# An audio-tower kernel: rope applied ahead of the q/k norm, products split between GpSimd and VectorE, one transpose where two were summed

## What was changed

Rope is applied to the raw q and k. ScalarE copies the product `ps_qk` to SBUF (`qk_copied`); GpSimd multiplies the copy with the cosines; VectorE multiplies `ps_qk` with the sines into a PSUM bank of its own (`ps_rot`), adds the cosine product there, and the norm's factor is applied last, out of that bank. TensorE then transposes one tile, `qk_n`, in place of two. The squares are still taken of the raw q and k. GpSimd adds the pair sums itself (`pooled_frames`), so that TensorE transposes one pooled tile. The order of the jobs on all engines and the assignment of the PSUM banks are new, and the last stage lies six steps behind the first.

```diff
-MIN_AHEAD, MAX_AHEAD = -5, 3
+MIN_AHEAD, MAX_AHEAD = -6, 3
...
-        ps_qk = banks[:, 0, :]
-        ps_v = banks[:, 1, 0:D]
-        ps_attn = banks[:, 1, 0:D]
-        ps_scores = banks[:, 2:2 + R, 0:C * A * T].rearrange("p r (c a t) -> p r c a t", c=C, a=A)
...
+        ps_v = banks[:, 2, 0:D]
+        ps_qk = banks[:, 5, :]
+        ps_qkT = banks[:, 4, :].rearrange("p (c t) -> p c t", c=2 * C)
+        ps_scores = banks[:, 3:3 + R, 0:C * A * T].rearrange("p r (c a t) -> p r c a t", c=C, a=A)
+        ps_attn = banks[:, 2, 0:D]
+        ps_rot = banks[:, 0, :]
...
@@ GpSimd @@
+            def pooled_frames(n, m):
+                back(pool, pT_mm, n, m, PAIR)
+                pool.wait_ge(pair_ok, n + 1)
+                nc.gpsimd.tensor_tensor(pooled[:, m % PAIR], pair_sum[:, m % PAIR, 0:D], pair_sum[:, m % PAIR, D:2 * D],
+                                        ALU.add).then_inc(pooled_ok, 1)
-            def rope_sine(n, m):
-                back(pool, qkT_mm, n, m, PAIR)
-                pool.wait_ge(qk_n_ok, n + 1)
-                for a in range(2):
...
             def rope_cosine(n, m):
...
+                back(pool, rot_ok, n, m, PAIR)
+                pool.wait_ge(qk_ok, n + 1)
...
-                    qk_n[:, m % PAIR].rearrange("p (h d) -> p h d", d=HD),
+                    qk[:, m % PAIR].rearrange("p (h d) -> p h d", d=HD),
...
             def order(at):
                 at(0, pair_frames)
+                at(-2, h_inverse_std)
+                at(0, pooled_frames)
                 at(-1, freq_sums)
-                at(-1, h_inverse_std)
+                at(-6, g_inverse_std)
+                at(-2, residual)
                 at(-5, residual1)
-                at(-5, g_inverse_std)
-                at(-2, rope_sine)
-                at(-2, rope_cosine)
-                at(-1, residual)
+                at(-1, rope_cosine)
...
@@ ScalarE @@
             def squares(n, m):
-                act.wait_ge(qk_mm, n + 1)
+                act.wait_ge(qk_ok, n + 1)
...
+            def qk_copied(n, m):
+                back(act, cos_ok, n, m, PAIR)
+                act.wait_ge(qk_mm, n + 1)
+                nc.scalar.activation(qk[:, m % PAIR], ps_qk, ACT.Copy).then_inc(qk_ok, 1)
...
@@ VectorE @@
+            def rope_sine(n, m):
...
+                back(dve, qk_n_ok, n, m, 1)
+                dve.wait_ge(sq_ok, n + 1)
+                for a in range(2):
+                    half = slice(a * HD // 2, (a + 1) * HD // 2)
+                    other = slice((1 - a) * HD // 2, (2 - a) * HD // 2)
+                    last = nc.vector.tensor_tensor(
+                        ps_rot.rearrange("p (h d) -> p h d", d=HD)[:, :, half],
+                        ps_qk.rearrange("p (h d) -> p h d", d=HD)[:, :, other],
+                        rope_sin[:, half].unsqueeze(1).to_broadcast([P, 2 * H, HD // 2]), ALU.mult)
+                last.then_inc(sin_ok, 1)
+
+            def rotated(n, m):
+                dve.wait_ge(sin_ok, n + 1)
+                dve.wait_ge(cos_ok, n + 1)
+                nc.vector.tensor_tensor(ps_rot, ps_rot, by_cos[:, m % PAIR], ALU.add).then_inc(rot_ok, 1)
+
             def normalised(n, m):
+                dve.wait_ge(rot_ok, n + 1)
                 dve.wait_ge(ss_rs_ok, n + 1)
-                back(dve, cos_ok, n, m, PAIR)
-                back(dve, sin_ok, n, m, PAIR)
+                back(dve, qkT_mm, n, m, PAIR)
                 nc.vector.tensor_tensor(
-                    qk_n[:, m % PAIR].rearrange("p (h d) -> p h d", d=HD), ps_qk.rearrange("p (h d) -> p h d", d=HD),
+                    qk_n[:, m % PAIR].rearrange("p (h d) -> p h d", d=HD), ps_rot.rearrange("p (h d) -> p h d", d=HD),
...
             def order(at):
+                at(-5, attn_added)
+                at(-2, norm_newton)
+                at(-3, den_inverse)
+                at(-3, attn_normalised)
+                at(-2, norm_inverse)
                 at(-5, g_statistics)
-                at(-5, h1T_low)
-                at(-5, g_moments)
-                at(-5, g_variance)
+                at(-2, normalised)
+                at(-6, g_variance)
+                at(-4, attn_low)
+                at(-6, mixed)
...
+                at(-1, rope_sine)
...
+                at(-1, rotated)
+                at(-1, square_sums)
...
@@ TensorE @@
             def pooled_transposed(n, m):
...
-                pe.wait_ge(pair_ok, n + 1)
-                back(pe, h_ok, n, m, 1)
-                transpose_sum(ps_pT, (pair_sum[:, m % PAIR, 0:D], pair_sum[:, m % PAIR, D:2 * D]), C).then_inc(pT_mm, 1)
+                back(pe, ss_rs_ok, n, m, 2)
+                pe.wait_ge(pooled_ok, n + 1)
+                transpose(ps_pT, pooled[:, m % PAIR], C).then_inc(pT_mm, 1)
...
             def qk_transposed(n, m):
...
-                pe.wait_ge(cos_ok, n + 1)
-                pe.wait_ge(sin_ok, n + 1)
-                transpose_sum(ps_qkT, (by_cos[:, m % PAIR], by_sin[:, m % PAIR]), 2 * C).then_inc(qkT_mm, 1)
+                back(pe, o_n_ok, n, m, 1)
+                pe.wait_ge(qk_n_ok, n + 1)
+                transpose(ps_qkT, qk_n[:, m % PAIR], 2 * C).then_inc(qkT_mm, 1)
...
             def order(at):
+                at(-1, qk_product)
+                at(-2, half_1_product)
+                at(-6, mix_product)
+                at(0, pooled_transposed)
+                at(-2, qk_transposed)
                 at(-5, h1_transposed)
-                at(-3, scores)
-                at(0, pooled_transposed)
-                at(-1, v_product)
-                at(-5, mix_product)
+                at(-2, v_product)
                 at(0, embedding)
-                at(-4, attn_transposed)
-                at(-3, attended)
+                at(-2, scores)
+                at(-4, attn_projection)
+                at(-3, attn_transposed)
                 at(0, h_transposed)
                 at(-1, half_0_product)
                 at(-2, mixing)
-                at(-4, attn_projection)
-                at(-2, qk_transposed)
-                at(0, qk_product)
-                at(-1, half_1_product)
+                at(-2, attended)
```

More of the change, by code:

```diff
@@ L52, in audio_tower @@
         banks = ctx.enter_context(nc.psum_tensor("banks", [P, 8, 512], F32))
-        ps_qk = banks[:, 0, :]
-        ps_v = banks[:, 1, 0:D]
-        ps_attn = banks[:, 1, 0:D]
-        ps_scores = banks[:, 2:2 + R, 0:C * A * T].rearrange("p r (c a t) -> p r c a t", c=C, a=A)
-        ps_r0_sq, ps_nu = banks[:, 2, 0:2 * H], banks[:, 2, 2 * H:4 * H]
+        ps_pT = banks[:, 1, 0:D].rearrange("p (c t) -> p c t", c=C)
+        ps_h = banks[:, 1, 0:D]
+        ps_hT = banks[:, 1, 0:D].rearrange("p (c t) -> p c t", c=C)
+        ps_v = banks[:, 2, 0:D]
+        ps_r0_sq, ps_nu = banks[:, 1, 0:2 * H], banks[:, 1, 2 * H:4 * H]
+        ps_qk = banks[:, 5, :]
+        ps_qkT = banks[:, 4, :].rearrange("p (c t) -> p c t", c=2 * C)
+        ps_scores = banks[:, 3:3 + R, 0:C * A * T].rearrange("p r (c a t) -> p r c a t", c=C, a=A)
         ps_av = banks[:, 3:3 + S, 0:H // 2 * (HD + 1)].rearrange("p q (i d) -> p q i d", d=HD + 1)
[L59 to L62, removed]
+        ps_oT = banks[:, 7, 0:D].rearrange("p (q n) -> p q n", q=S)
+        ps_attn = banks[:, 2, 0:D]
         ps_h1T = banks[:, 7, 0:D].rearrange("p (c t) -> p c t", c=C)
-        ps_mix = banks[:, 7, 0:D]
-        ps_qkT = banks[:, 7, :].rearrange("p (c t) -> p c t", c=2 * C)
+        ps_mix = banks[:, 3, 0:D]
+        ps_rot = banks[:, 0, :]
         ps_pos = banks[:, 7, 0:D]
-        ps_mean = (banks[:, 0, :], banks[:, 1, 0:D])
-        ps_half = (banks[:, 3, :], banks[:, 4, :])
-        ps_mixing = banks[:, 3, :].rearrange("p (c k n) -> p c k n", c=C, k=2)
+        ps_mean = (banks[:, 6, :], banks[:, 3, 0:D])
+        ps_half = (banks[:, 6, :], banks[:, 3, :])
+        ps_mixing = banks[:, 7, :].rearrange("p (c k n) -> p c k n", c=C, k=2)
         ident = sb("ident", [P, P])
@@ L96, in audio_tower @@
         pair_sum = sb("pair_sum", [P, PAIR, 2 * D])
+        pooled = sb("pooled", [P, PAIR, D])
         pT_hi, pT_lo = sb("pT_hi", [P, PAIR, C, P], F32R), sb("pT_lo", [P, PAIR, C, P], F32R)
@@ L104, in audio_tower @@
         ss, ss_ln, ss_r0, ss_rs = (sb(n, [P, RING, 2 * H]) for n in ("ss", "ss_ln", "ss_r0", "ss_rs"))
-        qk_n, by_cos, by_sin = (sb(n, [P, PAIR, 2 * D]) for n in ("qk_n", "by_cos", "by_sin"))
+        qk, by_cos, qk_n = (sb(n, [P, PAIR, 2 * D]) for n in ("qk", "by_cos", "qk_n"))
         kT = sb("kT", [P, PAIR, C, P])
@@ L130, in audio_tower @@
         out_sent = [sem(f"out_sent{i}") for i in range(RING)]
+        pooled_ok = sem("pooled_ok")
         pair_ok, pT_mm, pT_hi_ok, pT_lo_ok = sem("pair_ok"), sem("pT_mm"), sem("pT_hi_ok"), sem("pT_lo_ok")
@@ L137, in audio_tower @@
             sem(name) for name in ("ss_ln_ok", "ss_r0_ok", "ss_r0_sq_ok", "ss_nu_ok", "ss_rs_ok"))
-        qk_n_ok, cos_ok, sin_ok = sem("qk_n_ok"), sem("cos_ok"), sem("sin_ok")
+        qk_ok, cos_ok, sin_ok, rot_ok, qk_n_ok = (
```

(99 more changed lines are left out.)

## The computation

```python
# x: 64 x 256 x 256 f32
# token stage: sum of 4 frames / 4, with 32 position features, through W, plus b
h = einsum(concat([x.reshape(B, Mb, 4, D).sum(2) / 4, fourier]), W) + b      # 64 x 64 x 256
# attention on layernorm(h): 16 heads of 16
q, k, v = split(layernorm(h) @ Wqkv)
q, k = apply_rope(q), apply_rope(k)         # rot1 = x1*cos - x2*sin, rot2 = x1*sin + x2*cos
q = q / sqrt(sum(q * q, -1) + 1e-6)         # k likewise, per head
h = h + softmax(q @ k.T / sqrt(16)) @ v @ Wo + bo
# ffn: fft along the features, a sparse complex matrix, inverse fft, real part
h = h + real(ifft(fft(layernorm(h)) @ w)) + bias
```

## The kernel as it stood

| | |
|---|---|
| time, median of 3 | 314.65 us (313.5 to 316.65) |
| the profiled execution | 314.71 us |
| its span | 312.9 us |
| TensorE (PE) busy | 293.8 us, 94% |
| TensorE weight loads (PEld), overlapping | 252.3 us, 81% |
| VectorE (DVE) busy | 205.8 us, 66%, 619 instructions |
| ScalarE (ACT) busy | 169.4 us, 54% |
| GpSimd (POOL) busy | 207.0 us, 66% |

### Profiler output for the unedited kernel

One profiled execution on the slowest core, in us unless ns is written; L12 is line 12 of the kernel. 1 busy time (PEld: TensorE's weight loads), 2 busy tenths in 40 slices (PEclk: granted clock), 3 DMA queues, 4 the chain that ended last, 5 costly groups with the idle time before them and its releaser, 6 DMA issues.

```text
span 312.9 us, 12614 instructions
## 1 busy us (share of the span) xinstructions
PE 293.8 (94%) x4698; PEld 252.3 (81%) x4698; DVE 205.8 (66%) x619; ACT 169.4 (54%) x424; POOL 207.0 (66%) x267
## 2 busy tenths in 40 slices
PE   8788999999999999999999999999999999997764
PEld 8477878888888888888888888888988888885553
DVE  0474657777677777777677767778777776775332
ACT  2253666556555655566665655565556665564300
POOL 2266766777777877877777777787688777756211
PEclk9999999999999999999999999999999999999855
DMA  7923011223222222221122222222222000000000
GB/s 255 385 92 130 7 70 27 76 72 87 86 89 84 87 88 84 84 72 51 61 78 73 84 84 84 84 84 84 84 84 82 18 19 19 4 20 25 19 26 18
DMA packets 11546, 23.92 MB, mean 76 GB/s; under 512 B 1340, under 2 KB 7038, under 8 KB 11518
## 3 DMA queue, kind: packets, MB, share of 16 engines
q1 hardware_dynamic: 10032, 22.02, 21.2%
q10 hardware_dynamic: 1486, 1.51, 1.4%
HBM read 19.34 MB, written 4.19 MB: 75 GB/s over the span
## 4 chain that ended last, share of the span: by engine, by line
PE 67%; POOL 14%; issue 11%; DVE 4%; ACT 2%; ACTq 0%; POOLq 0%; DVEq 0%
PE banks L642 33%; PE banks L654 11%; PE banks L771 6%; PE banks L648 5%; PE banks L758 5%; POOL by_cos L274 4%; POOL by_sin L265 3%; POOL pair_sum L227 2%; PE banks L661 2%; POOL h_bf L257 2%; PE banks L782 2%; POOL h_bo L252 2%; PE banks L670 1%; DVE o_lo L514 1%; ACT o_hi L362 1%
## 5 line engine op out<-in xcount | busy, mean ns | idle before, releaser
L642 PE MATMUL banks<-w_hi,hT_hi 128*128 128x256 f32 (+1 forms) x128 | 48.5, 379 | 1.2 <-DVE hT_lo L508 1.1
L265 POOL TENSOR_TENSOR by_sin<-qk_n,const 128x256 f32<-128x256 f32 x64 | 45.4, 731 | 0.0
L227 POOL TENSOR_TENSOR pair_sum<-x_in 128x512 f32<-128x512 f32 x32 | 41.1, 1285 | 6.0 <-DMA x_in<-x 6.0
L245 POOL TENSOR_TENSOR g_rs<-g_ve,minus_half 128x1 f32<-128x1 f32 x32 | 17.5, 548 | 41.0 <-DVE g_ve L595 41.0
L642 PE MATMUL banks<-w_hi,hT_lo 128*128 128x256 f32 (+1 forms) x128 | 43.2, 337 | 0.0
L642 PE MATMUL banks<-w_lo,hT_hi 128*128 128x256 f32 (+1 forms) x128 | 42.9, 335 | 0.0
L240 POOL TENSOR_TENSOR h_rs<-eps_t,minus_half 128x1 f32<-128x1 f32 x32 | 17.9, 560 | 37.2 <-DVE eps_t L542 37.2
L274 POOL TENSOR_TENSOR by_cos<-qk_n,const 128x512 f32<-128x512 f32 x32 | 40.9, 1277 | 0.0
L523 DVE TENSOR_TENSOR h1T_lo<-banks,h1T_hi 128x256 fp32r<-128x256 f32 x32 | 13.6, 425 | 40.8 <-ACT h1T_hi L368 40.8
L771 PEld LDWEIGHTS banks<-v_one,e 64*64 64x64 f32 x2048 | 33.5, 137 | 5.5 <-issue 5.3
L771 PE MATMUL banks<-v_one,e 64*64 64x17 f32 x2048 | 36.7, 210 | 0.0
(11 more groups left out here) (88 smaller groups left out, 814.3 us busy)
## 6 DMA issues: line engine op xcount, KB each, us to landing
x_in<-x SPq DMA_DIRECT2D x32, 512.0 KB, 3.6
out<-y SPq DMA_DIRECT2D x32, 128.0 KB, 1.7
w_raw<-w_qkv SPq DMA_DIRECT2D x1, 512.0 KB, 4.5
dft_sb<-dft ACTq DMA_DIRECT2D x1, 384.0 KB, 2.9
w_raw<-w_tok ACTq DMA_DIRECT2D x1, 256.0 KB, 4.7
w_raw<-w_qkv SPq DMA_DIRECT2D x1, 256.0 KB, 6.0
w_freq<-w_re ACTq DMA_DIRECT2D x1, 256.0 KB, 8.3
w_raw<-w_o SPq DMA_DIRECT2D x1, 256.0 KB, 8.9
```

The source lines that it names most:

```text
L227: nc.gpsimd.tensor_tensor(pair_sum[:, m % PAIR], x_in[:, m % RING, 0:2 * D], x_in[:, m % RING, 2 * D:4 * D], ALU.add).then_inc(pair_ok, 1)
L245: nc.gpsimd.tensor_tensor(g_rs[:, m % RING], g_ve[:, m % RING], minus_half[:], ALU.pow).then_inc(g_rs_ok, 1)
L265: last = nc.gpsimd.tensor_tensor(by_sin[:, m % PAIR].rearrange("p (h d) -> p h d", d=HD)[:, :, half], qk_n[:, m % PAIR].rearrange("p (h d) ...
L642: mm = nc.tensor.matmul(ps, a[:, c, :], w[:, c, first:first + width], start=(c == 0 and k == 0), stop=(c == C - 1 and k == 2))
```

## Expected

The prediction took TensorE to bound the kernel before and VectorE the changed one: 32 tiles of 7.7 us are 246 us, plus 41 at the ends is 287, plus 7 for imperfect meshing and the later last stage is 294 us (284 to 307).

## Timing with the edit

The edit saved 3.6% of the run time.

The changed kernel takes 303.45 us (median of 4, 302.22 to 304.8) against 315.65 us for the kernel before in the same comparison: a ratio of 0.9639, 95% interval 0.9573 to 0.9704. The profiled execution took 303.77 us, its span is 302.2 us.

A forecast was written before the change was run, and what follows sets the result against it.

The forecast's parts named there:

- TensorE bounds the kernel before: Mid-run, 100 to 160 us: TensorE 99% busy at full clock, 144 matmuls and about 8.5 us a tile, 272 us for 32.
- The transposes' share, 1.25 us a tile: On TensorE: all of by_sin (29.7 us) and half of pair_sum (10.4) go, 40.1 us, leaving 7.25 us a tile.
- The limit moves to VectorE, at 7.7 us a tile: VectorE's own 6.2 us a tile plus 1.53 for sine products and sum; the gain is 0.8 us a tile, not 1.25.
- allowance of 7 us: Added to 287 us for two engines above 90% not meshing perfectly and the last stage lying one step further back.
- The ends, 41 us plus a share of the 7: Start and end of the span outside the 32 tiles: 41 us, kept unchanged, with part of the 7 us for the later last stage.
- The way to a slower kernel: VectorE without slack: 1.1 us a tile of waits on ScalarE or GpSimd make 8.8 us, about 323 us; chance of slower 0.07.

The follow-up runs named there:

- the narrow rope: Changed kernel with VectorE's sine products and rope sum made for the first head alone, semaphores and orders as they were: 296.16 us, ratio 0.9415.

## Afterwards

### Why the prediction was right in direction and range, and too large in size

The forecast was 294 us, with a range of 284 to 307: 7.7 us for each of 32 tiles, 41 us at the ends and 7 for waits. The changed kernel took 303.45 us beside 315.65 us for the kernel before: a gain of 12 us, where the forecast had about 21.

**The main cause.** The kernel is faster because TensorE, which sets the pace, has six transposes fewer in each tile. With these transposes put back into the changed kernel, each done twice, it took 314.37 us beside 314.42 us for the kernel before (ratio 0.9986, 0.9941 to 1.0032): nothing of the gain is left. With six taken out of the kernel before and all else as it was (so that the sine product and the upper pair sums stay out of the sum), the time fell from 314.42 to 294.49 us.

**TensorE bounds the kernel before: right.** It was judged from 99% busy and 8.5 us a tile. The quotient was rounded too high: 144 matmuls a tile and 1028 in 60 us give 8.4, and the period is 8.38 us in the trace. It fell to 7.74 us when only matmuls were taken away.

**The transposes' share, 1.25 us a tile: wrong, about twice too large.** This was the busy time of the removed groups over 32 tiles. A transpose lasts 0.27 us in the trace, while the next one starts 0.11 us after it. Busy time counts the tails that overlap, and once the transposes are gone the tail of another matmul covers the time. Six times 0.11 us is 0.66 us, and the measured fall of the period was 0.64. The error hid behind the next step, since the forecast took its limit from VectorE. The Trainium skill, "Perfetto Trace Analysis", section "Identifying the Most-Contended Engine", says that matmul busy time is a poor measure of how near a kernel is to its limit, because matmuls are pipelined; the trace agrees, with TensorE at 98% busy in the changed kernel while it waits 0.3 us a tile.

**The limit moves to VectorE, at 7.7 us a tile: wrong.** VectorE was busy 7.0 us a tile in the changed kernel (232.6 us less 8 of weight work, over 32), as its instructions overlap too: after one of 0.42 us the next starts 0.33 us later. The period is 8.04 us and not 7.7, and VectorE's load does not hold it there: with all of its work kept and one small job, the variance, moved to the head of its list, the period fell to 7.76 us and the time to 296.1 us. With nearly all of the new rope work taken away from it instead, the period fell only to 7.96 us. That 7.7 lies beside the 7.72 us that TensorE's own work would have left (8.38 less 0.66) is luck.

**What holds the period at 8.04 us: a chain of waits in the new orders.** On VectorE the variance stands behind the q/k normalisation, GpSimd's inverse root waits for it, the output waits 0.5 us for the root, and behind the output stands the low part of the pooled transpose, for which TensorE waits: the embedding's first matmul starts 0.33 us after its forerunner and not 0.12. With the variance moved to the head of the list this became 0.11 us and the period 0.28 us shorter. The forecast's allowance of 7 us for engines that don't mesh and a longer pipeline was for the right thing and too small: 32 times 0.34 us between 7.7 and 8.04 us, 11 us, were needed for the period alone. To move the pooled low part alone ahead of the output gave nothing that can be told from the noise (302.25 us, period 8.09): there it waited 0.69 us for ScalarE and held up the output and the sine product behind it, and the scores started 0.3 us later instead.

**The ends, 41 us plus a share of the 7: near by cancellation.** With 8.4 us a tile the kernel before has 44 us at its ends and not 41; from its period of 8.38 us they are 44.7. In the changed kernel the span less 32 periods is 302.2 - 257.3 = 44.9 us, the same, but its parts changed by much more. The first four periods are 6.2 us longer in sum, and one later period is 3.1 us too long. The drain after the last embedding is 9.6 us shorter (27.42 against 37.04 us), as the outputs of the last four tiles come 2.0 to 2.7 us apart in the new order and 6.9 to 7.8 us in the old. The order may not be all of it: TensorE's clock was granted at 0.50, the 1.2 GHz level, over the last 13 us of the kernel before, and at 1.00, 2.4 GHz, in the changed kernel to its end. It fell in the ten us from 290 us, in which TensorE was busy for 7.42, after 7.97 in the ten before; the changed kernel had been busy for 7.76 of ten us ahead of its own last stretch. The windows of TensorE, before and after (length, busy, granted clock, DMA share, GB/s):

```profile
290.00:300.00 10.00, 7.42 (x121) 0.72 0.05 15
300.00:313.00 13.00, 6.72 (x24) 0.50 0.06 20
```

```profile
280.00:290.00 10.00, 7.76 (x202) 1.00 0.05 16
290.00:303.00 13.00, 6.28 (x44) 1.00 0.13 42
```

In the fill it is the other way round, with a lower clock in the changed kernel, which had been busy for 2.43 of the 5 us from 10 to 15 us:

```profile
10.00:20.00 10.00, 5.36 (x23) 0.81 0.78 286
20.00:30.00 10.00, 9.39 (x53) 0.68 0.16 54
```

The kernel before was busy 7.25 of 10 us there, at 1.00 in both stretches. With the six transposes put back into the changed kernel the first four periods were still 5.9 us longer than in the kernel before, and the drain still 6.3 us shorter. So most of both goes with the new orders and stages, and 3.4 us of the drain with the transposes. How far the orders work through the clock was not isolated.

**The way to a slower kernel, 1.1 us of waits a tile between sine product, sum and normalisation: did not come.** The wait for the cosine product is 0.4 us in sum over 32 tiles. What cost time was a wait elsewhere, at 0.3 us a tile.

### What to carry to other kernels

Price the removal of matmuls by the distance between starts in the timeline, not by the group's busy time: here 0.11 against 0.21 us each. When a pace-setting engine gets lighter, follow each new wait of that engine back through the other engines' fixed lists; a tiny job (a variance of one column, 0.14 us) in the wrong place cost 0.28 us a tile here, more than 1.1 us of added work did in the steady part (0.08), and moving it gave back 7 us, 1.8 of them in one long period. Fill and drain can change by nearly as much as the whole gain, so compare them by themselves before a cause is named for the sum.

### What the runs showed of the hardware

- 128-column fp32 transposes in a row start 0.11 us apart at the full clock, though the trace gives each 0.27 us. The Trainium skill, "TensorE: Matmul & The Clock Gate", section "Back-to-back issue gap", gives about 81 ns for N=128 in a stream of weight loads and matmuls; these transposes are slower than that, and the measurement decides here.
- An untransposed fp32 product of 128 columns appears as two matmuls, and six of them took 1.36 us between starts, twice what six transposes take.
- Dense matmuls of 256 columns start 0.12 us apart. The scores, 32 small matmuls on 32 rows each, start 0.21 us after the last dense one; the first dense one starts 0.20 us after the last of the scores and the second 0.22 us after that. After transposes there is no such cost: the first dense matmul starts 0.03 us after the last transpose and the second 0.20 us later, together 0.23 us, which is what a transpose and a matmul take.
- In the changed kernel TensorE stood still for 1.74 us in the midst of the attended products at 109.65 us, with no wait that the profile names, and its granted clock was 0.50 from 112 to 115 us: successive 512-column matmuls 0.43 us apart instead of 0.23. That is the period of 11.18 us:

```profile
111.39 0.40 PE L787 MATMUL banks<-v_one,e 64*64 64x17 f32 x10 [1.74 <-issue]
...
112.31 0.63 PE L672 MATMUL banks<-w_lo,hT_hi 128*128 128x512 f32 x1
112.74 0.63 PE L672 MATMUL banks<-w_hi,hT_lo 128*128 128x512 f32 x1
```

The kernel with the variance moved pauses at the same products at 108.2 us (1.67 us between two starts, where it is 1.95 in the changed kernel, and a period of 9.43 us), the one with the transposes doubled at 85.9 us (1.59 us, a period of 9.95 us); the one with the narrow rope has no such pause, nor has the kernel before. Its cause is open.
